# The value projection of a two-FFN state-space block: three rounded products, or one float32 product

## The edit

The value projection takes the squared key and the scaled `w_v` as they are, in plain float32: four matmuls for each token tile in place of twelve. The casts and subtractions that made the halves of the key and of the weights are gone, with their semaphores and buffers; the softplus's positive part has a buffer of its own instead of sharing `relu`. `PE_COST` has no entry for V any more, so that each of its four steps counts 1.0 in the timetable (12 x 0.25 = 3 before), and the whole table is cut anew.

```diff
-PE_COST = {"T": 0.8, "Z": 0.5, "C": 0.3, "V": 0.25}
-PE_STEPS = {"T": 1, "Z": 1, "K": DG, "R": DG, "V": 3 * DG, "P": DG, "C": 1, "D": 1}
-ACT_STEPS = {"T": 2, "Z": 1, "K": 3, "R": 1, "V": 0, "P": 2, "C": 1, "D": 2}
+PE_COST = {"T": 0.8, "Z": 0.5, "C": 0.3}
+PE_STEPS = {"T": 1, "Z": 1, "K": DG, "R": DG, "V": DG, "P": DG, "C": 1, "D": 1}
+ACT_STEPS = {"T": 2, "Z": 1, "K": 2, "R": 1, "V": 0, "P": 2, "C": 1, "D": 2}
...
-        if p[0] == "K":
-            split_at[p, k] = give_pool(at, "K" + p[1], k)
...
-            pool.tensor_scalar(w_v_raw, w_v_raw, 0.25, None, ALU.mult).then_inc(v_scaled, 1)
-            pool.wait_ge(v_high, 1)
-            pool.tensor_tensor(w_v_low[:].bitcast(F32R), w_v_raw, w_v_high[:], ALU.subtract)
+            pool.tensor_scalar(w_v[:], w_v[:], 0.25, None, ALU.mult).then_inc(consts, 1)
...
-            def split_key(it, j, which, k):
-
-                pool.wait_ge(rounded, count(it, rounded, DG * ffn_number(KIND[which], j) + k + 1))
-                pool.tensor_tensor(key_low[:, k].bitcast(F32R), relu[:, k], key_high[:, k], ALU.subtract).then_inc(
-                    key_split, 1)
...
-            act.wait_ge(v_scaled, 1)
-            act.copy(w_v_high[:].bitcast(F32R), w_v_raw).then_inc(v_high, 1)
-            act.wait_ge(consts, 2)
+            act.wait_ge(consts, 3)
...
-                    act.activation(relu[:, k], src, ACT.Relu).then_inc(free, 1)
-                elif what == "K" and step == 2:
-                    act.wait_ge(squared, count(it, squared, DG * ffn_number(KIND[piece[1]], j) + k + 1))
-                    act.copy(key_high[:, k].bitcast(F32R), relu[:, k]).then_inc(rounded, 1)
+                    act.activation(key[:, k], src, ACT.Relu).then_inc(free, 1)
...
-                    return ((key_low if part == 1 else key_high)[:, c, cols].bitcast(F32R),
-                            (w_v_low if part == 2 else w_v_high)[:, c].bitcast(F32R))
+                    return key[:, c, cols], w_v[:, c]
...
-                        pe.wait_ge(key_split, count(it, key_split, DG * (ffn_number(KIND[piece[1]], j) + 1)))
+                        pe.wait_ge(squared, count(it, squared, DG * (ffn_number(KIND[piece[1]], j) + 1)))
```

More of the change, by code:

```diff
@@ L22 @@
 F32 = mybir.dt.float32
-F32R = mybir.dt.float32r
 ALU = mybir.AluOpType
@@ L84, in timetable @@
     pool = [[] for _ in range(N)]
-    begun_at, filled_at, read_at, split_at, normed_at = {}, {}, {}, {}, {}
+    begun_at, filled_at, read_at, normed_at = {}, {}, {}, {}
     steps = [(lag, p, k, s) for p, k, lag in ORDER for s in range(PE_STEPS[p[0]])]
@@ L134, in timetable, with check_order @@
         normed_at[kind] = at
-    check_order(begun_at, filled_at, read_at, split_at, normed_at)
+    check_order(begun_at, filled_at, read_at, normed_at)
     return pe, act, dve, pool
-def check_order(begun_at, filled_at, read_at, split_at, normed_at):
+def check_order(begun_at, filled_at, read_at, normed_at):
     for piece in ("T1", "T2", "Z"):
@@ L148, in check_order @@
         assert begun_at["K" + which, 0] > max(read_at["T" + which, g] for g in range(DG)), ("K", which)
-        assert begun_at["V" + which, 0] > max(split_at["K" + which, g] for g in range(DG)), ("V", which)
+        assert begun_at["V" + which, 0] > max(read_at["K" + which, g] for g in range(DG)), ("V", which)
     assert begun_at["P", 0] > max(read_at["Z", g] for g in range(DG))
@@ L208, in macaron_kernel @@
         w_k = sb("w_k", [P, DG, D])
-        w_v_high = sb("w_v_high", [P, DG, D])
-        w_v_low = sb("w_v_low", [P, DG, D])
+        w_v = sb("w_v", [P, DG, D])
         w_x = sb("w_x", [P, DG, PROJ])
@@ L228, in macaron_kernel @@
         carry = sb("carry", [P, 2, 2, DG])
-        relu = sb("relu", [P, DG, T])
-        key_high = sb("key_high", [P, DG, T])
-        key_low = sb("key_low", [P, DG, T])
+        key = sb("key", [P, DG, T])
+        positive = sb("positive", [P, DG, T])
         gate = sb("gate", [P, TT, D])
@@ L242, in macaron_kernel @@
         h = sb("h", [P, 2, DG, T])
-        w_v_raw = h[:, 0]
         state = sb("state", [P, N, DG])
@@ L256, in macaron_kernel @@
         consts = sem("consts")
-        v_scaled = sem("v_scaled")
-        v_high = sem("v_high")
         a_exp = sem("a_exp")
@@ L272, in macaron_kernel @@
         squared = sem("squared", 2 * DG)
-        rounded = sem("rounded", 2 * DG)
-        key_split = sem("key_split", 2 * DG)
         x_added = sem("x_added", 2 * TT)
@@ L340, in _ @@
             for dst, src in ((eye[:], ident), (mu[:, 0], mu_r), (mu[:, 1], mu_k), (b_x[:], xp_b),
-                             (neg_a[:], a_log), (w_k[:], wk_t), (w_r[:], wr_t), (w_v_raw, wv_t), (w_x[:], xp_t),
+                             (neg_a[:], a_log), (w_k[:], wk_t), (w_r[:], wr_t), (w_v[:], wv_t), (w_x[:], xp_t),
                              (w_dt[0:RANK, :], dt_t), (w_dt[RANK:RANK + 1, :], dt_b)):
@@ L432, in step_sizes @@
                     pool.wait_ge(log_done, count(it, log_done, DG * j + g + 1))
-                    pool.tensor_tensor(dt[:, j % 2, g], dt[:, j % 2, g], relu[:, g], ALU.add).then_inc(
+                    pool.tensor_tensor(dt[:, j % 2, g], dt[:, j % 2, g], positive[:, g], ALU.add).then_inc(
                         dt_ready, 1)
-            def split_key(it, j, which, k):
-                pool.wait_ge(rounded, count(it, rounded, DG * ffn_number(KIND[which], j) + k + 1))
-                pool.tensor_tensor(key_low[:, k].bitcast(F32R), relu[:, k], key_high[:, k], ALU.subtract).then_inc(
-                    key_split, 1)
             def driving_terms(it, j):
@@ L476, in body @@
                             add(it, j, what[1], k)
-                        if what[0] == "K":
-                            split_key(it, j, what[1], k)
                         if what[0] == "N":
@@ L533, in read_bank @@
                             act.wait_ge(scratch_in, at)
-                    if what == "K" and k == 0 and KIND[piece[1]] == 0:
+                    if what == "D" and k == 0:
                         if (at := count(it, dt_ready, DG * j)) is not None:
                             act.wait_ge(dt_ready, at)
-                    if what == "D" and k == 0:
-                        last = ffn_number(1, j - 2) if j >= 2 else ffn_number(0, j)
-                        act.wait_ge(key_split, count(it, key_split, DG * (last + 1)))
                     if what == "C":
@@ L555, in read_bank @@
                 elif what == "K" and step == 0:
-                    act.activation(relu[:, k], src, ACT.Relu).then_inc(free, 1)
-                elif what == "K" and step == 2:
-                    act.wait_ge(squared, count(it, squared, DG * ffn_number(KIND[piece[1]], j) + k + 1))
-                    act.copy(key_high[:, k].bitcast(F32R), relu[:, k]).then_inc(rounded, 1)
+                    act.activation(key[:, k], src, ACT.Relu).then_inc(free, 1)
                 elif what == "K":
                     act.wait_ge(*read_through(it, j, piece, k))
-                    act.activation(relu[:, k], relu[:, k], ACT.Square).then_inc(squared, 1)
+                    act.activation(key[:, k], key[:, k], ACT.Square).then_inc(squared, 1)
                 elif what == "R":
@@ L578, in read_bank @@
                 elif what == "D":
-                    act.activation(relu[:, k], src, ACT.Relu).then_inc(free, 1)
+                    act.activation(positive[:, k], src, ACT.Relu).then_inc(free, 1)
             def normalize(it, j, kind, t, phase):
@@ L623, in _ @@
             dve.memset(dt_r[RANK:RANK + 1, :], 1.0).then_inc(consts, 1)
-            dve.wait_ge(consts, 2)
+            dve.wait_ge(consts, 3)
             def scan(it, j, n, g):
@@ L725, in _ @@
             pe.wait_ge(weights_in, WEIGHTS_LOADED)
-            pe.wait_ge(consts, 2)
+            pe.wait_ge(consts, 3)
             def turn_h(it, j, m, t):
@@ L741, in operands @@
             def operands(piece, k, step):
-                c, part = step % DG, step // DG
+                c = step
                 cols = slice(k * P, (k + 1) * P)
```

## The program it belongs to

```python
x = x + 0.5 * ffn(layernorm(x))      # first
x = x + scan(layernorm(x))           # selective state-space scan, 16 states
x = x + 0.5 * ffn(layernorm(x))      # second, same weights

def ffn(x):
    x_prev = x shifted by one token
    xr = mu_r * x + (1 - mu_r) * x_prev
    xk = mu_k * x + (1 - mu_k) * x_prev
    r = sigmoid(xr @ W_r.T)                    # the gate
    k_act = square(relu(xk @ W_k.T))           # the key
    return r * (k_act @ W_v.T)                 # W_v: the value projection

# scan: dt, B, C from x @ x_proj.T; for each state n and channel d
#   h[t] = exp(dt[t] * A[n]) * h[t-1] + dt[t] * x[t] * B[t, n];   y[t] = sum over n of h[t] * C[t, n]
```

## Where the time went without the edit

| | |
|---|---|
| time, median of 3 runs (lowest to highest) | 4709.05 us (4706.69 to 4709.15) |
| profiled execution: span | 4708.3 us, mean granted clock 0.964 |
| PE busy, instructions | 4042.5 us (86%), 17664 |
| DVE busy | 4483.4 us (95%), 5729 |
| ACT busy | 2977.6 us (63%), 4899 |
| POOL busy | 3513.1 us (75%), 2188 |

### Profiler output for the unedited kernel

One profiled execution on the slowest core, in us unless ns is written; L12 is line 12 of the kernel. 1 busy time (PEld: TensorE's weight loads), 2 busy tenths in 40 slices (PEclk: granted clock), 3 DMA queues, 4 the chain that ended last, 5 costly groups with the idle time before them and its releaser, 6 DMA issues. The chain is left out here.

```text
span 4708.3 us, 62495 instructions
## 1 busy us (share of the span) xinstructions
PE 4042.5 (86%) x17664; PEld 2490.8 (53%) x17664; DVE 4483.4 (95%) x5729; ACT 2977.6 (63%) x4899; POOL 3513.1 (75%) x2188
## 2 busy tenths in 40 slices
PE   5788988988988888988888888988988888988966
PEld 3455555555555555555555555555555555555544
DVE  1899999999999999999999999999999999999995
ACT  3566766656766666766666666666766666766653
POOL 2777787777887787777777777777877777877773
PEclk8799999999999999999999999999999999999978
DMA  1011111111110111110111110111110111110110
GB/s 67 27 41 46 50 50 37 41 50 46 50 50 28 51 50 46 50 51 28 50 46 49 51 46 32 50 46 51 50 46 32 50 46 50 50 46 32 41 41 23
DMA packets 73416, 210.50 MB, mean 45 GB/s; under 512 B 6273, under 2 KB 6529, under 8 KB 72642
## 3 DMA queue, kind: packets, MB, share of 16 engines
q1 hardware_dynamic: 73026, 205.98, 12.5%
HBM read 171.35 MB, written 34.60 MB: 44 GB/s over the span
## 5 line engine op out<-in xcount | busy, mean ns | idle before, releaser
L468 POOL TENSOR_TENSOR dbx<-u,b_all 128x2048 f32<-128x2048 f32 x512 | 2333.4, 4557 | 1.4 <-issue 1.2
L505 ACT ACTIVATE dec<-dt,neg_a 128x512 f32<-128x512 f32 x2048 | 1417.0, 692 | 1407.8 <-DVE h L636 1362.7
L636 DVE TENSOR_TENSOR_SCAN h<-dec,state,dbx 128x512 f32<-128x512 f32 x1536 | 1951.2, 1270 | 25.3 <-POOL state L452 11.1
L737 PEld LDWEIGHTS h_tok<-eye,h 128*128 128x128 f32 x8192 | 1011.6, 144 | 1452.5 <-issue 1147.4
L737 PE MATMUL h_tok<-eye,h 128*128 128x128 f32 x8192 | 1292.9, 282 | 504.3 <-DVE h L636 416.2
L652 DVE SCALAR_TENSOR_TENSOR xs<-h_tok,bc_tok,xs 128x512 f32<-128x512 f32 x2048 | 1484.1, 725 | 27.1 <-PE h_tok L737 24.1
L787 PE MATMUL ring<-mixed,w_k 128*128 128x512 f32 x2048 | 1016.2, 611 | 41.3 <-DVE mixed L686 41.3
L787 PE MATMUL ring<-w_r,mixed 128*128 128x512 f32 x2048 | 996.3, 595 | 0.0
L636 DVE TENSOR_TENSOR_SCAN h<-dec,dbx 128x512 f32<-128x512 f32 x512 | 618.4, 1208 | 14.4 <-ACT dec L505 12.7
L426 POOL TENSOR_TENSOR xs<-xs,gated 128x512 f32<-128x512 f32 x256 | 327.3, 1284 | 331.6 <-DVE gated L700 328.4
L787 PEld LDWEIGHTS ring<-mixed,w_k 128*128 128x128 f32 x2048 | 354.0, 197 | 268.3 <-issue 251.5
(11 more groups left out here) (54 smaller groups left out, 3010.8 us busy)
## 6 DMA issues: line engine op xcount, KB each, us to landing
b_all<-scratch_b SPq DMA_DIRECT2D x256, 512.0 KB, 3.6
xs<-in_x SPq DMA_DIRECT2D x32, 1024.0 KB, 5.5
out_y<-xs SPq DMA_DIRECT2D x32, 1024.0 KB, 5.2
w_k<-in_wk_t SPq DMA_DIRECT2D x1, 1024.0 KB
w_r<-in_wr_t SPq DMA_DIRECT2D x1, 1024.0 KB
h<-in_wv_t SPq DMA_DIRECT2D x1, 1024.0 KB
scratch_b<-bc_t SPq DMA_DIRECT2D x64, 16.0 KB
w_x<-in_xp_t SPq DMA_DIRECT2D x1, 192.0 KB
```

What stands on the lines that cost most here:

```text
L468: pool.tensor_tensor(dbx[:, n % 2], u[:], b_n, ALU.mult).then_inc(dbx_ready, 1)
L505: act.activation(dec[:, unit % 2], dt[:, j % 2, g], ACT.Exp, scale=neg_a[:, g, n:n + 1]).then_inc(dec_ready, 1)
L636: dve.tensor_tensor_scan(h[:, n % 2, g], dec[:, unit % 2], dbx[:, n % 2, g], 0.0 if j % PER_BATCH == 0 else state[:, n, g:g + 1], ALU.mult ...
L737: ins = pe.transpose(h_tok[:, unit % 2, g * P:(g + 1) * P], h[:, m % 2, g, t * P:(t + 1) * P], eye[:])
```

## Timing with the edit

New time over old: 1.0328, so slower.

The changed kernel took 4862.52 us (median of four runs, 4859.31 to 4868.86), beside 4709.1 us for the kernel before: a ratio of 1.0328, with a 95% interval of 1.0313 to 1.0343. It is 153 us slower.

What follows compares the result with a forecast made beforehand. VectorE, busy 95% of the span, was taken to bound the scan stretches. The ramps giving back about 1.4 us and h_tok waits growing 10 to 30 us led to 4721 us, range 4698 to 4765.

Steps and rivals of the forecast that it cites:

- the two ends of the kernel: Ramps at start and end: about 6.4 us of weight preparation go, longer V tiles cost 5 us, about 1.4 us come back.
- a token tile of the value projection (V): V product on TensorE: four plain float32 matmuls take 3.44 us a tile, 0.63 more, adding 5 us per chunk.
- this work has room on average: Between the ramps: TensorE's 5 us more per chunk fits on average in a period of some 141 us that VectorE fills.
- the denser table: K and R phases hold 3.5 instructions instead of 3.3; VectorE's h_tok waits grow 0.3 to 1 us per chunk, 10 to 30 us.
- ScalarE does not set the pace: Casts leave ScalarE and subtractions leave GpSimd; neither engine was held to set the pace.
- The strongest way to not slower: In bare stretches VectorE's extra work still covers TensorE, and lighter GpSimd load removes some short VectorE waits: 4700 us.

## Looking back

### Why the prediction got the direction and not the size

The main cause of the 153 us is the new cut of the timetable, not the new arithmetic. With V's steps priced so that the pieces keep their old phases, the plain float32 product took 4728.4 us, 21 us more than the kernel before measured with it (4707.2). With the old three-product arithmetic and the new price, the kernel took 4848.6 us, 141 us more. The two together make 162 us, and the change measured 153.

- **That the two ends of the kernel, where TensorE works alone, give 1.4 us back: right.** The first scan started 4.0 us earlier, since VectorE's first statistics start at 20.97 us instead of 27.53 and the first V pieces are longer, and the tail is 2.9 us longer: 1.2 us come back.
- **That a token tile of the value projection (V) takes 3.44 us in place of 2.81, 5 us more TensorE work per chunk: right in size.** Measured was 3.43 us. One plain product is two instructions, 0.86 us, against 0.234 us for one float32r matmul (2.81 us for twelve), a factor of 3.7. The Trainium skill, FP8 and Floating Point Precision, under TensorE Precision Notes, has true FP32 as four passes through the array. The measured factor of 3.7 over float32r is close to that; no run here shows the passes themselves.
- **That this work has room on average: right for the average.** In the old cut it cost 21 us of the 160 us (32 x 5) that it amounts to. But not every stretch had room: in phases 40 to 47 of the kernel before TensorE was busy for all of a window of 12.00 us.
- **That the denser table makes VectorE wait for the transposes, 10 to 30 us in all: this is the step that failed. It was right in kind; the term was mis-sized and its place was wrong.** The waits of the sums for `h_tok` grew from 24.1 to 102.0 us, by 78 us, and the loop by 5.26 us per chunk, 158 us over chunks 1 to 30, where the prediction had 0.3 to 1 us per chunk. VectorE's waits for V's products (78.4 to 110.7 us) and for ScalarE's decays (16.2 to 45.5 us) grew as well, and the prediction's sum had no such growth in the loop. The prediction spread the loss thinly over the K and R phases. Phases 22 to 39, mostly K and R, grew by 0.23 us per chunk, and most bare phases in them stayed at 1.83 us. Phases 40 to 47 grew by 3.37 us; they hold C (the transposes of B and C), D0 to D3 (the products for dt) and the last gate products, R22 and R23. An average of 3.5 instructions per phase says nothing of what falls into one phase: there the new cut puts the end of R22, C and D0 into one, where it had C and D0 alone.
- **That ScalarE does not set the pace: wrong in these phases.** The prediction did not look at who frees the ring bank, the PSUM buffer of a product, and in what order. The new cut also turned ScalarE's order about, so that it read D0 before the gate of R22, and the third D product waits for the bank that this gate frees: 34.9 us in 30 waits, none before. Behind it TensorE's granted clock stood at the 1.2 GHz level in phases 40 to 47 for 92 us over chunks 1 to 30, against none before. In the 17 chunks with 3.4 us of it there, these phases took 18.3 us; in the five with 6.8 us, 20.0 us; in the eight with none, 16.8 to 17.2 us. With ScalarE's order alone put right, TensorE's table left as it was, the wait was 0.51 us in place of 1.18, the half clock in these phases was gone and the kernel took 4805.8 us: 57 us of the loss hang on that order.
- **The strongest way to not slower, that VectorE's other work covers TensorE's and GpSimd's lighter load saves VectorE some waits, 4700 us: did not come.** VectorE's waits for GpSimd did go (8.9 to 0.7 us for `dbx`, 11.1 us for `state` to none), but they are small against the 153 us, and the lighter load is not shown to be why: with the old three-product arithmetic in the new cut, GpSimd's load unchanged, they are 0.6 us and none as well.

What stays open: with the order put right the new cut still costs some 77 us more than the old one (4805.8 against 4728.4 us), in phases 40 to 47 (16.39 against 14.86 us per chunk), 0 to 7 (18.19 against 17.56) and 48 to 56 (24.87 against 24.29). Moving D0 and D2 a phase later on TensorE as well changed nothing (4804.7 us). With the order put right VectorE's sums still wait 77.5 us for the transposes, where in the old cut with the same arithmetic they wait 27.3 us. The new cut also gives TensorE one product step more in phases 40 to 47 than the old (three V steps for one, one R step less), some 0.86 us by the measured product. That such phases, where TensorE's two products and transposes take 2.15 us and VectorE has 1.83 us of work, make up the rest is argued from the timelines and was not tested by itself. The half clock's own share of the 57 us was not parted from that of the shorter wait by a run; phases 40 to 47 with it against those without (a mean of 18.22 against some 16.9 us in each of 30 chunks) make it about 40 us, an estimate.

### What to carry to other kernels

Where a fixed table spreads one engine's work, changing the price of one piece moves all the others, so compare the two tables piece by piece, on every engine, before costing the arithmetic: here the arithmetic cost 21 us and the table 141. Read the table where the bottleneck engine has nothing else to do, and follow each reused buffer to the instruction that frees it; average slack over a chunk does not pay for one overfull phase. Trying the new arithmetic in the old table, and the old arithmetic in the new one, parts the two in two runs.

### What was not expected of the hardware

A wait of 1.18 us was dearer than its length. After it, in the chunk that was followed, the granted clock was 0.50 for 6.8 us, and TensorE's busy time read 6.80 of 6.80 us, so that only the clock and the durations (1.06 us for four transposes, 0.60 otherwise) give it away. After the wait of 0.51 us at the same place, with ScalarE's order put right, the clock stayed at 2.4 GHz in this stretch in all of chunks 1 to 30. The Trainium skill, TensorE: Matmul & The Clock Gate, Part 1, has it that "the default state is throttled, and activity releases the throttle", and the half clock behind TensorE's wait agrees with that.

The length of the wait alone does not decide it. The same 1.18 us was followed by no half clock in seven chunks of the changed kernel, and in the kernel before TensorE waited longer just ahead of the same stretch and the clock stayed at 1.00, as it does in the 12.00 us from 2202 on:

```profile
2200.73 0.65 PE L737 MATMUL h_tok<-eye,h 128*128 128x128 f32 x4 [1.83 <-DVE h L636]
```

What does decide it stays open.

Where VectorE had enough work of its own, the half clock cost nothing that shows. In the kernel before, phases 48 to 56 took 24.16 us in 12 of the 14 chunks with some 3.4 us of half clock there, and in 10 of the 16 chunks without. VectorE has more to do there: several of these phases take 3.1 us, where a bare one takes 1.83.
